# Two fused graph layers on one core: the second layer's sums kept in node order, with scales, x1 and output passed in other pieces

**Profile.** The page is one execution under the profiler, slowest core; times in us unless marked ns, Lnnn a source line. Parts: engine busy times, 40 slices in busy tenths (PEclk is TensorE's granted clock), DMA queues, the critical chain, the costliest instruction groups (busy, mean ns, idle before and its releaser), DMA issues. The chain is left out here.

```text
span 2621.8 us, 26301 instructions
## 1 busy us (share of the span) xinstructions
PE 2537.4 (97%) x8370; PEld 1530.6 (58%) x8370; DVE 1732.7 (66%) x1910; ACT 1424.1 (54%) x1618; POOL 1963.9 (75%) x1636
## 2 busy tenths in 40 slices
PE   6999999999999999999999999999999999999977
PEld 3555655565666566656666566665655655666434
DVE  4776776577657766675667566675566665666766
ACT  4666675567556655674546544466444465444223
POOL 4777698679878888698878978778778788786122
PEclk8999999999999999999999999999999999999998
DMA  9999999889989997999889889897898977887995
GB/s 276 260 255 263 237 239 246 199 187 227 268 196 227 242 247 191 225 248 227 212 237 207 216 203 239 221 223 184 208 248 208 238 186 201 218 220 179 305 254 117
DMA packets 495025, 588.82 MB, mean 225 GB/s; under 512 B 18340, under 2 KB 453544, under 8 KB 494888
## 3 DMA queue, kind: packets, MB, share of 16 engines
q10 hardware_dynamic: 243040, 315.59, 47.8%
q1 hardware_dynamic: 251848, 271.55, 43.0%
HBM read 548.80 MB, written 38.27 MB: 224 GB/s over the span
## 5 line engine op out<-in xcount | busy, mean ns | idle before, releaser
L1046 DVE TENSOR_TENSOR sq_all<-lg,sq_all 128x1024 f32<-128x1024 f32 x512 | 624.0, 1219 | 706.3 <-ACT lg L661 706.3
L881 PE MATMUL lg<-q_sb,k_sb 128*128 128x512 f32 x3072 | 946.6, 443 | 24.0 <-DVE sq_all L1046 23.3
L900 PE MATMUL acc<-sq_all,m_sb 128*128 128x512 f32 x2048 | 968.2, 595 | 0.0
L1039 DVE STREAM_TRANSPOSE adjT<-nat 128x1024 f32<-128x1024 f32 x784 | 942.6, 1225 | 35.4 <-DMA nat<-in_adj 31.0
L661 ACT ACTIVATE lg<-lg,small 128x1024 f32<-128x1024 f32 x512 | 554.6, 1083 | 587.2 <-PE lg L881 572.5
L881 PEld LDWEIGHTS lg<-q_sb,k_sb 128*128 128x128 f32 x3072 | 580.7, 190 | 318.6 <-issue 177.7
L482 POOL TENSOR_TENSOR degp<-degp,adjT 128x512 f32<-128x512 f32 x496 | 636.2, 1283 | 63.2 <-DVE adjT L1039 22.0
L488 POOL TENSOR_TENSOR adj_lo<-adjT,adj_hi 128x1024 fp32r<-128x1024 f32 x214 | 507.0, 2375 | 216.8 <-ACT adj_hi L668 216.3
L484 POOL TENSOR_TENSOR degp<-degp,adjT 128x512 f32<-128x512 f32 x496 | 636.0, 1282 | 38.9
L657 ACT ACTIVATE sq_all<-adjT 128x1024 f32<-128x1024 f32 x512 | 538.0, 1051 | 103.6 <-DVE adjT L1039 90.8
L900 PEld LDWEIGHTS acc<-sq_all,m_sb 128*128 128x128 f32 x2048 | 385.6, 190 | 292.2 <-issue 255.2
(11 more groups left out here) (110 smaller groups left out, 751.8 us busy)
## 6 DMA issues: line engine op xcount, KB each, us to landing
nat<-in_adj SPq DMA_DIRECT2D x392, 512.0 KB, 7.7
nat<-in_adj ACTq DMA_DIRECT2D x392, 512.0 KB, 10.1
k_sb<-k_split ACTq DMA_DIRECT2D x56, 1024.0 KB, 10.9
m_sb<-messages ACTq DMA_DIRECT2D x56, 512.0 KB, 11.7
y_s<-y_split SPq DMA_DIRECT2D x21, 512.0 KB, 12.8
k_split<-k_sb SPq DMA_DIRECT2D x8, 1024.0 KB, 8.5
q_split<-sT SPq DMA_DIRECT2D x14, 512.0 KB, 10.2
q_sb<-q_split ACTq DMA_DIRECT2D x14, 512.0 KB, 11.4
```

The costliest lines, as they stand in the source:

```text
L881: last = nc.tensor.matmul(lg[g % 2][:, bank(slot)], k_sb[j % 2][:, kp, tile_at(2 * t.v + slot)], q_sb[:, qp, bank(h)], start=(kp == 0 and ...
L900: last = nc.tensor.matmul(acc[:, bank(h)], m_sb[j % 2][:, tile_at(2 * t.v + slot)], sq[g % SQR][:, bank(slot)], start=(at in (0, V) and sl ...
L1039: nc.vector.transpose(adjT[t.n % RING][:, :].rearrange("p (k c s) -> p k c s", k=2, s=BLK), nat[ch.buf][:, :, 2 * t.v * BLK:(2 * t.v + 2) ...
L1046: nc.vector.tensor_tensor(sq[g % SQR][:, :], lg[g % 2][:, :], sq[g % SQR][:, :], ALU.mult).then_inc(gated, 1)
```

**Starting point.**

| | before |
|---|---|
| median of 3 runs | 2618.43 us (2614.45 to 2621.06) |
| profiled execution, its own time | 2623.92 us |
| span of its profile | 2621.8 us |
| PE busy | 2537.4 us (97%) |
| DVE busy | 1732.7 us (66%) |
| ACT busy | 1424.1 us (54%) |
| POOL busy | 1963.9 us (75%) |
| DMA moved | 588.82 MB, mean 225 GB/s |

**Task.**

```python
# layer one
messages = x @ W_msg + b_msg
q, k = messages @ W_q, messages @ W_k
gates = sigmoid(q @ k.T / sqrt(128) + gate_bias) * adj * adj
updated = relu(concat([x, gates @ messages], 1) @ W_upd + b_upd)
x1 = layernorm(x + layernorm(updated) * gamma + beta)
# layer two
a_hat = adj + eye(N)
s = rsqrt(sum(a_hat, -1))
h = ((a_hat * s[:, None] * s[None, :]) @ x1) @ W1 + b1
out = layernorm(x1 + relu(h))
```

**Modification.** Where a hop's result is added to `sT`, it is no longer permuted: `sT` now holds node order, and the transposed `y` is added to it through the permuted view instead. PE reads the 128 columns of each `z` tile from `sT` with a stride of 8 elements, so that partition `m`, slot `k`, holds node `8*m + k`. A partition then holds eight consecutive nodes, 4 KB in a row of DRAM. `x1` is stored to DRAM in plain node order (four DMAs of 128 KB in pieces of 512 bytes, issued by SP; before one of 512 KB in pieces of 4 KB, issued by ACT) and loaded in the new order in pieces of 4 KB. The scales `s` are needed in the new order too: SP writes each block's 1024 scales to DRAM as single elements of 4 bytes, and loads all 8192 once, in the tail, in pieces of 32 bytes. The output of blocks 0 to 6 is one DMA each in pieces of 4 KB, issued by ACT straight after the normalisation (before four DMAs of 128 KB in pieces of 512 bytes, issued by SP); the last block's two halves are one DMA each in pieces of 2 KB.

```diff
@@ -35,10 +35,10 @@
 EXTRA = 1
 
 MID = dict(cols=-20, beta=-16, evac0=-3, deg=0, evac1=1, deg_rd=1, upd=3, rows=3, rows_rd=4, relu=5, stat1=7, inv1=8,
-           norm1a=12, norm1b=13, gamma=14, affine=16, stat2=18, inv2=18, norm2a=21, norm2b=22, ya=23, yb=24, x1=24,
+           norm1a=12, norm1b=13, gamma=14, affine=16, stat2=18, inv2=18, norm2a=21, norm2b=22, ya=23, yb=24, x1=27, scales=16, scales_in=20,
            yhi=25, ylo=25, keep=27, yt0=26, yadd0=27, yt1=28, yadd1=29)
 LAST = dict(MID, upd=2, rows=2, rows_rd=3, relu=3, stat1=4, norm1a=4, norm1b=4, gamma=5, affine=5, stat2=7,
-            ya=7, yb=7, norm2a=8, norm2b=8, x1=8, yt0=10, yadd0=11, yt1=10, yadd1=11)
+            ya=7, yb=7, norm2a=8, norm2b=8, x1=10, scales=7, scales_in=10, yt0=10, yadd0=11, yt1=10, yadd1=11)
 HALVES = (range(KT // 2), range(KT // 2, KT))
 FIN = dict(res=0, z=1, scale=2, bias=2, stat=3, inv=3, norm=5, out=5)
 PRO = dict(xt=0, xt_rd=1, mt=1, mt_rd=2, m=2, m_rd=3, qhi=3, qlo=4, k=4, khi=5, klo=5, keep=6)
@@ -181,10 +181,11 @@
     k_dram = nc.dram_tensor("k_split", (P, 2, N), F32, kind="Internal").ap()
     m_dram = nc.dram_tensor("messages", (NC, P, CW), F32, kind="Internal").ap()
     xT_dram = nc.dram_tensor("x_transposed", (P, N), F32, kind="Internal").ap()
-    x1_dram = nc.dram_tensor("x_layer1", (NC, P, CW), F32, kind="Internal").ap()
+    x1_dram = nc.dram_tensor("x_layer1", (N, D), F32, kind="Internal").ap()
     yf_dram = nc.dram_tensor("y_whole", (NC, P, CW // 2), F32, kind="Internal").ap()
     ys_dram = nc.dram_tensor("y_split", (NC, P, CW), F32, kind="Internal").ap()
 
+    dn_dram = nc.dram_tensor("scales", (NC, CW), F32, kind="Internal").ap()
     yl_dram = nc.dram_tensor("y_late", (P, CW // 2), F32, kind="Internal").ap()
 
     ctx = ExitStack()
@@ -234,6 +235,7 @@
         y_rows = agg_col[:, :]
         f_res, f_t = ([t[:, :] for t in two] for two in (m_sb, (degp, rows_sb)))
         f_o = f_t
+        dinv_n = w_ut[:, 0:NC * KT]
 
         acc = ctx.enter_context(nc.psum_tensor("acc", [P, CW], F32))
         hop_ps = ctx.enter_context(nc.psum_tensor("hop_ps", [P, CW], F32))
@@ -241,7 +243,7 @@
 
         const_in, made, vec_ps, vec_done, wt_ps, wt_rd, wg_ps, wg_rd = sems(
             "const_in", "made", "vec_ps", "vec_done", "wt_ps", "wt_rd", "wg_ps", "wg_rd")
-        first_in, bias_in, nm_rd, yl_kept, yl_in, sd_rd, rs_rd, o_late = sems("first_in", "bias_in", "nm_rd", "yl_kept", "yl_in", "sd_rd", "rs_rd", "o_late")
+        first_in, dn_kept, dn_in, bias_in, nm_rd, yl_kept, yl_in, sd_rd, rs_rd, o_late = sems("first_in", "dn_kept", "dn_in", "bias_in", "nm_rd", "yl_kept", "yl_in", "sd_rd", "rs_rd", "o_late")
         nat_in = sems(*(f"nat_in{n}" for n in range(NAT + EXTRA)))
         k_in, m_in, q_in = sems("k_in0", "k_in1"), sems("m_in0", "m_in1"), sems("q_in0", "q_in1")
         x_in, xT_kept, k_kept, m_kept = (sems(n + "0", n + "1") for n in ("x_in", "xT_kept", "k_kept", "m_kept"))
@@ -276,6 +278,9 @@
         def by_slot(t):
             return t.rearrange("p (k d) -> p k d", k=KT)
 
+        def by_node(t, k):
+            return t.rearrange("p (m k) -> p k m", k=KT)[:, k, :]
+
         def bank(b):
             return slice(b * RB, (b + 1) * RB)
 
@@ -345,11 +350,9 @@
             return max(t.hop for t in gates[rg * RANGE:(rg + 1) * RANGE] if t.col == c)
 
         def store_half(eng, half):
-            for a in range(A):
-                first = (NC - 1) * CW + a * (CW // A) + half * (CW // A // 2)
-                dst = out[first:first + CW // A // 2, :].rearrange("(k r) d -> r k d", r=BLK)
-                src = by_slot(f_o[1][a * BLK:(a + 1) * BLK, :])[:, half * KT // 2:(half + 1) * KT // 2, :]
-                eng.dma_start(dst, src).then_inc(out_done[1], DMA)
+            part = slice(half * KT // 2, (half + 1) * KT // 2)
+            dst = out[(NC - 1) * CW:NC * CW, :].rearrange("(m k) d -> m k d", k=KT)[:, part, :]
+            eng.dma_start(dst, by_slot(f_o[1])[:, part, :]).then_inc(out_done[1], DMA)
 
         def load_extra(eng, parts):
             eng.wait_ge(agg_done, GATES)
@@ -390,25 +393,37 @@
 
             def load_cols(c):
                 sp.wait_ge(xT_kept[c % 2], DMA * (c // 2 + 1))
-                sp.wait_ge(x1_kept, DMA * c)
+                sp.wait_ge(x1_kept, A * DMA * c)
                 sp.wait_ge(y_rd, 2 * c)
                 sp.dma_start(rows_sb[:, :], xT_dram[:, col_at(c)]).then_inc(cols_in, DMA)
                 for a in range(A):
                     src = x[c * CW + a * (CW // A):c * CW + (a + 1) * (CW // A), :].rearrange("(k r) d -> r k d", r=BLK)
                     sp.dma_start(by_slot(res_sb[a * BLK:(a + 1) * BLK, :]), src).then_inc(xres_in, DMA)
 
+            def keep_scales(c):
+                sp.wait_ge(inv1, c + 1)
+                for a in range(A):
+                    dst = dn_dram[c, a * (CW // A):(a + 1) * (CW // A)].rearrange("(k r) -> r k", r=BLK)
+                    sp.dma_start(dst, dinv[a * BLK:(a + 1) * BLK, c * KT:(c + 1) * KT], allow_slow_non_contiguous=True).then_inc(dn_kept, DMA)
+
+            def load_scales():
+                sp.wait_ge(dn_kept, A * DMA * NC)
+                sp.wait_ge(upd_ps, NC)
+                sp.dma_start(dinv_n.rearrange("m (c k) -> m c k", c=NC), dn_dram.rearrange("c (m k) -> m c k", k=KT)
+                             ).then_inc(dn_in, DMA)
+
+            def keep_x1(c):
+                sp.wait_ge(x1_rd, 2 * (c + 1))
+                for a in range(A):
+                    dst = x1_dram[c * CW + a * (CW // A):c * CW + (a + 1) * (CW // A), :].rearrange("(k r) d -> r k d", r=BLK)
+                    sp.dma_start(dst, by_slot(res_sb[a * BLK:(a + 1) * BLK, :])).then_inc(x1_kept, DMA)
+
             def load_res(c):
                 if c == 0:
-                    sp.wait_ge(x1_kept, DMA * NC)
+                    sp.wait_ge(x1_kept, A * DMA * NC)
                     sp.wait_ge(agg_done, GATES)
                 sp.wait_ge(zr_rd, max(0, c - 1))
-                sp.dma_start(f_res[c % 2], x1_dram[c]).then_inc(res_in[c % 2], DMA)
-
-            def store_out(c):
-                sp.wait_ge(o_rd, c + 1)
-                for a in range(A):
-                    dst = out[c * CW + a * (CW // A):c * CW + (a + 1) * (CW // A), :].rearrange("(k r) d -> r k d", r=BLK)
-                    sp.dma_start(dst, by_slot(f_o[c % 2][a * BLK:(a + 1) * BLK, :])).then_inc(out_done[c % 2], DMA)
+                sp.dma_start(f_res[c % 2], x1_dram[c * CW:(c + 1) * CW, :].rearrange("(m k) d -> m (k d)", k=KT)).then_inc(res_in[c % 2], DMA)
 
             load_x(0)
             load_chunk(sp, 0, (0, 1))
@@ -441,16 +456,19 @@
                     load_late()
                 if (c := at_mid("cols", step)) is not None:
                     load_cols(c)
+                if (c := at_mid("scales", step)) is not None:
+                    keep_scales(c)
+                if at_mid("scales_in", step) == NC - 1:
+                    load_scales()
+                if (c := at_mid("x1", step)) is not None:
+                    keep_x1(c)
                 if (c := at_fin("res", step)) is not None:
                     load_res(c)
-                if (c := at_fin("out", step)) is not None:
-                    if c < NC - 1:
-                        store_out(c)
-                    else:
-                        sp.wait_ge(o_rd, NC)
-                        store_half(sp, 0)
-            sp.wait_ge(out_done[0], A * DMA * (NC // 2))
-            sp.wait_ge(out_done[1], A * DMA * (NC // 2 + 1))
+                if at_fin("out", step) == NC - 1:
+                    sp.wait_ge(o_rd, NC)
+                    store_half(sp, 0)
+            sp.wait_ge(out_done[0], DMA * (NC // 2))
+            sp.wait_ge(out_done[1], DMA * (NC // 2 + 1))
 
         @block.gpsimd
         def _(pool):
@@ -615,10 +633,6 @@
                 act.dma_start(q_sb[:, :, bank(h)].bitcast(F32), q_dram[:, :, rg * CW + h * RB:rg * CW + (h + 1) * RB]
                              ).then_inc(q_in[h], DMA)
 
-            def keep_x1(c):
-                act.wait_ge(x1_rd, 2 * (c + 1))
-                act.dma_start(x1_dram[c], res_sb[:, :]).then_inc(x1_kept, DMA)
-
             def keep_y(c):
                 act.wait_ge(ylo_rd, c + 1)
                 act.dma_start(yf_dram[c], y_f[2][:, :]).then_inc(y_kept, DMA)
@@ -710,18 +724,24 @@
                 nc.scalar.activation(pairs(y_s[2][:, 0, :]), units(y_rows, 1), ACT.Copy).then_inc(yhi_rd, 1)
 
             def scale_z(c):
+                act.wait_ge(dn_in, DMA)
                 act.wait_ge(z_ps, c + 1)
                 act.wait_ge(deg_ps, NC)
                 act.wait_ge(x1_rd, 2 * NC)
-                act.wait_ge(out_done[c % 2], A * DMA * (c // 2))
+                act.wait_ge(out_done[c % 2], DMA * (c // 2))
                 for k in range(KT):
                     last = nc.scalar.activation(f_t[c % 2][:, tile_at(k)], lg[c % 2][:, tile_at(k)], ACT.Copy,
-                                                scale=dinv[:, c * KT + k:c * KT + k + 1])
```

(27 more changed lines are left out.)

**Effect.** The edit hardly moved the run time (+0.46%).

The changed kernel is slower. In 13 runs of each, side by side, its median is 2631.84 us (2625.81 to 2641.32), that of the kernel before 2621.06 us (2610.69 to 2629.39); the ratio is 1.0046 (95% interval 1.0034 to 1.0059), which is 12 us. (The ratios here are estimates over all the runs of both kernels, so they can differ a little from the quotient of the two medians, which is 1.0041 here.) The profiled execution after took 2628.21 us with a span of 2625.7 us. The two profiled executions differ by only 4 us, because that of the kernel before is one of its longer ones and that of the kernel after one of its shorter ones. Each kernel has one profile: the ratio tells what an edit is worth, the profile where in the tail it lies.

A forecast was written before the change was run, and what follows sets the result against it. The tail was taken as bound by DMA, its recovery of up to 16 us limited by the block chain to 14 us; less 3 to 4 us, that made 11 us faster: 2607 us, range 2598 to 2620.

The forecast's parts named there:

- the deduction of 3 to 4 us: Taken off the 14 us gain: last block's small scale and x1 pieces, SP's wait for scales, perhaps slower strided weight reads.
- the prediction's first sentence: Until about 2500 us PE is busy without a gap, so scales and smaller x1 pieces there cost little.
- six steps: Tail: six block-to-block steps from the first block's end at about 2499 us put the seventh at some 2601 us.
- the tail was held back by DMA: Tail: 512-byte output pieces make DMA inefficient, about 13 us over five outputs; SP stands 70 us at output stores.
- The pace of the chain: Tail, scale through normalisation: blocks follow 16.5 us apart, and the new issue on ACT adds about 0.5 us each.
- The gross gain: Tail: PE could win back up to 16 us, but the block chain limits this to 14 us at most.
- The feared way out of range: ACT's output stores stall in a full queue, 2 to 4 us each; about 2627 us with scales' wait; slower given 0.11.

**Why the prediction was wrong.**

The forecast was 2607 us, 11 us faster; measured was 12 us slower than the kernel before (2631.84 us against 2621.06), outside the range of 2598 to 2620 us and on the other side.

**Main cause: the scales' way through DRAM, in the last moment before layer two's first block can end.** With the store and load of the scales taken out and all else of the change left, the kernel took 2615.46 us, a ratio of 0.9984 to the kernel before, against 1.0046 with them: 16 us. (With x1 stored and loaded as before the change, the scales' trip alone costs 8 us: 1.0013 with it, 0.9981 without.) In the trace, the last block's 1024 scales, single elements of 4 bytes and 4 KB in all, take 11.3 us to land after the last of their four issues, and from 2457 to 2463 us all queues together move 38 to 41 GB/s where the kernel before moved 194 and 307. The `adj` that was not loaded then is loaded later, in a stretch where DMA is full; SP's four x1 stores, queued behind it, take 7.1 us to issue and 13.5 us more to land, and SP's next four `adj` issues take 11.1 us; the first x1 load, which comes after both, is issued at 2483.1 instead of 2471.7 us. DVE waits 13.1 us for it ahead of transposes that PE needs, and PE stands for 12.3 us, from 2493.5 us on. In that wait the granted clock falls from 1.00 to 0.50, the lower of its two levels (2.4 and 1.2 GHz), and stays there until 2510 us: the first four hop matmuls took 3.78 us, where four took 1.98 us at a clock of 1.00 in the kernel with the old scales, x1 and z weights. Nothing was lost ahead of this: the two pairs of `adj` loads that SP and ACT issue at 2457.8 us come at 2459.1 us in the kernel before and at 2461.8 us without the scales. From there to the end of the span the changed kernel takes 167.9 us and the one without the scales 153.6 us, 14 of the 16 us.

**The step that failed** is the deduction of 3 to 4 us for "the last block's scales and x1 go out in small pieces in the full stretch, SP waits for them, and the strided weight reads may be slower". It named the place, and its size was wrong: scales and x1 together cost 17 us (ratio 1.0046 with both, 0.9981 without either). It was kept small by the prediction's first sentence, that PE is busy without a gap until about 2500 us, so that what the change does there costs little. PE did stay busy for 36 us after the scales' pieces ran at 2457 us; the delay travelled on through SP's queue and reached PE at 2493.5 us as a wait for the first x1 load. Two things were left out: that the other queues' transfers nearly stop behind the 1024 pieces, and that three transfers in a row (scales out, x1 out, x1 in) lie ahead of the first block of the tail's chain (scale, bias, moments, inversion, normalisation, block after block). Its six steps then cannot catch up, since each takes about as long as PE's own work on a block.

**What was right.** That the tail was held back by DMA, and that the output's small pieces and SP's wait for them were the reason: with x1 and scales handled as before, and the z weights contiguous, so that only the output's pieces, their issue by ACT and the order of the sums remained, the kernel took 2608.32 us, ratio 0.9966, and moved 316 GB/s from 2500 to 2540 us instead of 247. How much of this is owed to the larger pieces and how much to the SP queue that no longer waits was not taken apart. The pace of the chain, forecast as 17 us per block (16.5 us and 0.5 us for the new issue), was right too: 16.6 to 17.0 us there, and the seventh block ended at 2601.8 us, forecast as 2601.

**What was too large.** The gross gain was forecast as 14 us; side by side it is 9 us (0.34%). That is for the kernel with the old scales, x1 and z weights (2608.32 against 2617.23 us). The spans of the two profiled executions do differ by 14.5 us (2621.8 and 2607.3), but the profiled execution of the kernel before took 2623.92 us, 3 to 7 us over the medians of its sets of runs (2617.23 to 2621.06 us), so part of the forecast gain was only its distance from a usual run.

**The feared way out of range** was another one: ACT's issues of the output's stores stalling in a full queue, with 2 to 4 us each. In the trace they took 0.34 to 0.37 us each. The kernel was slower, but not by that.

**The stride of the weight reads** makes PE's z block last about twice as long, 3.68 instead of 1.78 us from its first matmul to the first of the next hop (1.95 and 3.84 us in the timeline, whose last matmul overlaps that hop), so 15 us over eight blocks. It costs little: put alone into the kernel before, it makes a ratio of 1.0015 (0.9999 to 1.0032), about 4 us; taken out of the changed kernel, 1.0039 instead of 1.0046. In the changed kernel PE with the stride needs 13.7 + 3.7 = 17.4 us per block, and the chain through ACT and POOL needs 16.6 to 17.0 us, so all that the stride can cost is their difference and the last block's z. With x1 and scales as before, the kernel took 2612.57 us with the stride (2608.47 to 2618.01) and 2608.32 us without it (2607.17 to 2609.6): 4 us, and only one of the ten runs with the stride lies inside the range of those without.

**Open:** whether the 4.7 us that SP waited for the scales' landing matters besides what their pieces do to the DMA engines. The x1 that SP stores next was ready at 2462.3 us and its issue began at 2463.9 us, so the wait alone held it back by 1.6 us at most; a kernel that separates the two was not run. Nor was one that has only the store of the scales or only their load. The packet records of the trace suggest that the load has a part in it: its 1024 pieces of 32 bytes ran in SP's queue from 2470.4 to 2476.9 us, and the x1 stores' pieces, issued right behind it, only from 2475.2 to 2482.3 us.

**What to carry to other kernels.**

Price a DMA by the number of its pieces and by where it stands, not by its bytes: a scatter of 4-byte elements belongs into a stretch where nothing soon waits for what is queued behind it, never ahead of a load that the first item of a serial chain waits for. The other seven blocks' scales, the same pieces in the midst of layer one, cost nothing that the profiles show: from 250 to 2440 us PE was busy 2159.6 us with them and 2159.8 us in the kernel before. When a layout change makes a large transfer better and needs a small side table in the new order, look first at when the last entry of the table is known; that table's round trip can cost more than the large transfer gains. And when a tail is a chain of equal steps that run near the pace of the busiest engine, its start time is its end time: a delay of the first step was not caught up here.

**What the runs showed of the hardware.**

Very small pieces can hold up the transfers of other queues as well, and longer than they run themselves. By the packet records of the changed kernel's trace, the last block's 1024 pieces of 4 bytes took some 9 ns each and had all run between 2456.9 and 2458.1 us, but their DMAs landed only at 2463.5 us. In between, the `adj` loads issued at 2457.8 us hardly moved, neither SP's nor those of ACT in a queue of its own: 0, 43 and 32 GB/s in the three stretches of 2 us after the issue, at a DMA share of 0.04, 0.36 and 0.47, with single pieces of 1 KB that took up to 1.0 us (median 46 ns). Without the scales the first two such stretches had 103 and 363 GB/s. The two other traces that have this scatter show the hole too, with 34 and 44 GB/s in the worst 3 us. What the engines wait for in that time, no record shows. The same pieces cost less elsewhere: after the scatters of the first six blocks the rate fell to 113 to 159 GB/s in the worst 3 us, where the kernel before had 196 or more.

Reading PE's weights at a stride of 8 float32 elements took 335 ns for 128x128 (median, 312 to 338 ns) against 192 ns contiguous. The page "SBUF — State Buffer" of the Trainium skill, in its note on SBUF cachelines under "Door 1: The DMA port swizzle", states 16-byte lines and a stride of 4 float32 as the widest that is free; the trace agrees that 8 is not. On DVE the change of view costs nothing that can be seen, though its permuted view has runs of 32 elements and so does not test this stride: the adds of the hops, now plain, stayed at 686 ns on average, and those of `y`, now permuted, at 652 to 664 ns.

The kernels scatter differently: ten runs with x1, scales and z weights as before lay within 2.4 us (2607.17 to 2609.6), ten with only x1 and scales as before within 9.5 us (2608.47 to 2618.01), and the 31 of the kernel before beside them within 20 us (2608.64 to 2629.05). Why a run of one kernel is long or short was not looked into.
